# Weights of head pair 0: f32 on the queue of the x tiles, cast by GpSimd

## The diff under test

The three weight tiles of head pair 0 get a buffer `wst` of 12 KB a partition in f32, in memory that the attention uses later. SyncE issues their loads right behind x tile 7. GpSimd waits for them behind its sixth `xnb` (`i == 5`) and casts them with three copies, and TensorE's first projection waits for these copies in place of the DMAs. The count for the next loads into the same weight buffer goes down by one load.

```diff
+        wst = sb(st_a, "wst", 3072, F32)
...
+        s_wl = sem("s_wl")
+        s_wc = sem("s_wc")
...
                 sy.dma_start(out=xt[i % 6][:, :], in_=x_h[row:row + 128, :]).then_inc(s_xl[i % 6], 16)
+                if i == 7:
+                    for k, w_h in enumerate((wq_h, wk_h, wv_h)):
+                        sy.dma_start(out=wst[:, k * 1024:(k + 1) * 1024], in_=w_h[0]).then_inc(s_wl, 16)
...
-                if i == 2:
-                    load_w(0)
+                if i == 5:
+                    ge.wait_ge(s_wl, 48)
+                    for k in range(3):
+                        ge.tensor_copy(out=wqkv[0][:, k * 1024:(k + 1) * 1024],
+                                       in_=wst[:, k * 1024:(k + 1) * 1024]).then_inc(s_wc, 1)
...
                     if met[0] == 0:
-                        te.wait_ge(s_w[0], 48)
+                        te.wait_ge(s_wc, 3)
...
                 if r == 0 and g < NP - 1:
-                    te.wait_ge(s_w[(g + 1) % 2], 48 * ((g + 1) // 2 + 1))
+                    te.wait_ge(s_w[(g + 1) % 2], 48 * ((g + 1) // 2 + (g + 1) % 2))
```

## The computation

```python
def reference(x, Wq, bq, Wk, bk, Wv, bv, Wo, bo, Wr, W1, b1, Wo2, bo2, gamma, beta):
    xn = _layernorm(x)                       # x: 4 x 4096 x 1024, f32
    # attention: 16 heads of 64, full softmax over 4096 keys, then relu and a norm
    Q, K, V = xn @ Wq + bq, xn @ Wk + bk, xn @ Wv + bv
    a = norm(relu(softmax(Q K^T / 8) V @ Wo + bo))
    # one of 8 experts for each token, by argmax of xn @ Wr.T
    f = norm(gelu(xn @ W1[e] + b1[e]) @ Wo2 + bo2 + xn) * gamma + beta
    return x + a + f
```

## The kernel as it stood

| | us |
|---|---|
| time, median of 3 runs | 1702.21 (1699.4 to 1702.54) |
| the profiled execution, its own time | 1701.96 |
| its span on the slowest core (core 3) | 1700.3 |
| spans of the cores of die 0 | 1698.7, 1699.9, 1693.0, 1700.3 |
| spans of the cores of die 1 | 1691.3, 1690.6, 1691.5, 1691.0 |

### Its profile

One profiled execution on the slowest core, in us unless ns is written; L12 is line 12 of the kernel. 1 busy time (PEld: TensorE's weight loads), 2 busy tenths in 40 slices (PEclk: granted clock), 3 DMA queues, 4 the chain that ended last, 5 costly groups with the idle time before them and its releaser, 6 DMA issues.

```text
span 1700.3 us, 43911 instructions; the slowest of 8 cores (1690.6 to 1700.3 us)
## 1 busy us (share of the span) xinstructions
PE 1605.8 (94%) x16133; PEld 965.8 (57%) x16133; DVE 820.1 (48%) x1532; ACT 1274.6 (75%) x1490; POOL 577.9 (34%) x875
## 2 busy tenths in 40 slices
PE   4889999999999999999999998999899999999995
PEld 3665655564565565565555564454666666666662
DVE  5732444664343353453452453467355454546644
ACT  4769999999999999999999999996533332332220
POOL 3433333333333223223222222342444344444310
PEclk8989999999999999999999999999999999999998
DMA  8527668657656556556555558986876566665621
GB/s 233 191 39 138 132 123 146 135 94 117 95 88 93 76 74 93 76 77 89 77 75 75 77 75 151 164 163 201 263 275 216 195 204 219 210 208 189 194 104 48
DMA packets 66805, 233.37 MB, mean 137 GB/s; under 512 B 14944, under 2 KB 17632, under 8 KB 57376
## 3 DMA queue, kind: packets, MB, share of 16 engines
q0 software_dynamic: 51328, 181.72, 51.9%
q1 hardware_dynamic: 14688, 48.44, 9.0%
q10 hardware_dynamic: 576, 0.32, 0.1%
HBM read 293.34 MB, written 96.99 MB: 230 GB/s over the span
## 4 chain that ended last, share of the span: by engine, by line
PE 75%; ACT 14%; issue 4%; DVE 4%; DMA 2%; another core or an unknown queue 0%; ACTq 0%; DVEq 0%; SPq 0%; POOL 0%; POOLq 0%
PE accAB L1104 18%; PE zp L872 14%; PE yp L885 13%; ACT P L1389 13%; PE sc L1093 11%; PE fbAB L984 8%; PE fbAB L991 4%; PE yp L1248 2%; DMA xt<-xseq 2%; PE fbAB L933 1%; PE fbAB L1148 1%; PE yp L912 1%; PE fbAB L940 1%; DVE V L1544 1%; DVE tiny L1556 1%
## 5 line engine op out<-in xcount | busy, mean ns | idle before, releaser
L1389 ACT ACTIVATE P<-sc,tiny 128x1024 bf16<-128x1024 f32 x1024 | 1031.6, 1218 | 11.1 <-PE sc L1093 10.8
L1104 PE MATMUL accAB<-P,V 64*128 64x512 bf16 x4096 | 619.9, 376 | 6.0 <-issue 1.6
L772 POOL DMA_DIRECT2D w1bf<-w_c x512 | 252.4, 494 | 605.7 <-ACT P L1389 600.9
L1093 PE MATMUL sc<-QT,KT 64*128 64x512 bf16 x2048 | 404.0, 378 | 23.1 <-ACT P L1389 16.4
L1298 ACT ACTIVATE hT<-zp,b1s 128x256 bf16<-128x256 f32 (+6 forms) x256 | 118.0, 462 | 234.5 <-PE zp L872 206.7
L872 PE MATMUL zp<-xeT,w1r 128*128 128x256 bf16 (+6 forms) x2048 | 274.8, 279 | 4.5 <-ACT hT L1298 4.4
L1104 PEld LDWEIGHTS accAB<-P,V 64*128 64x128 bf16 x4096 | 225.1, 93 | 79.9 <-issue 29.3
L885 PE MATMUL yp<-wo,hT 128*128 128x512 bf16 x1024 | 257.7, 379 | 0.0
L872 PEld LDWEIGHTS zp<-xeT,w1r 128*128 128x128 bf16 x2048 | 199.6, 98 | 88.0 <-issue 5.6
L1093 PEld LDWEIGHTS sc<-QT,KT 64*128 64x128 bf16 x2048 | 124.8, 93 | 207.9 <-issue 186.3
L984 PE MATMUL fbAB<-xnT,wqkv 64*128 64x512 bf16 (+1 forms) x1664 | 223.0, 335 | 0.8 <-DVE V L1544 0.6
(11 more groups left out here) (200 smaller groups left out, 1220.2 us busy)
## 6 DMA issues: line engine op xcount, KB each, us to landing
w1bf<-w_c POOLq DMA_DIRECT2D x512, 128.0 KB, 3.4
xt<-xseq SPq DMA_DIRECT2D x32, 512.0 KB, 4.6
xr<-xseq SPq DMA_DIRECT2D x16, 512.0 KB, 5.4
wo2bf<-wo_c POOLq DMA_DIRECT2D x64, 128.0 KB, 3.3
wo<-wo2bf SPq DMA_DIRECT2D x16, 512.0 KB, 6.4
res_scr<-rt SPq DMA_DIRECT2D x13, 512.0 KB, 5.1
xn_scr<-xo SPq DMA_DIRECT2D x16, 256.0 KB, 4.6
wqkv<-wq_c POOLq DMA_DIRECT2D x8, 256.0 KB, 4.4
```

Source lines behind the costliest of these rows:

```text
L772: ge.dma_start(out=w1bf[k * 128 + 32 * j:k * 128 + 32 * (j + 1), :], in_=w1_h[k][32 * j:32 * (j + 1)]).then_inc(s_w1c[k % 4], 16)
L1093: ins = te.matmul(sc[n % 2][:, h * 512:(h + 1) * 512], KT[g % 2][h * 64:(h + 1) * 64, c * 128:(c + 1) * 128], QT[g % 2][h * 64:(h + 1) * 6 ...
L1104: return te.matmul(acc[h][:, :], V[(n // 128) % 2][lo:lo + 64, c * 192 + h * 64:c * 192 + h * 64 + 128], P[n % 7][lo:lo + 64, h * 512:(h + ...
L1389: se.activation(out=P[n % 7][:, :], in_=sc[n % 2][:, :], func=AF.Exp, bias=negm[g % 2][:, :], scale=0.125).then_inc(s_P, 1)
```

## Timing with the edit

New time over old: 1.0028, so close to no change.

| | before | after |
|---|---|---|
| median of 20 runs each, us | 1705.16 | 1707.13 |
| ratio after / before, 95% interval | | 1.0028 (1.0015 to 1.0041) |
| profiled execution: time / span of the slowest core, us | 1701.96 / 1700.3 (core 3) | 1711.24 / 1709.6 (core 1) |

The medians also hold some disturbed executions, which the ratio leaves out. So the kernel is 0.28% slower, about 4.8 us, and a ratio of 1 lies outside the interval. 1707.13 us also lies above the predicted range, but about 3 us of its distance from the forecast 1702.0 us are the base's own: the kernel before had a median of 1702.21 us over the three runs known then, and 1705.16 us over twenty.

A forecast was written before the change was run, and what follows sets the result against it. Waits for x tiles were taken to bound the first 45 us, PE the rest. Terms: -0.6 us of DMA saving + 0.5 us of leaking casts, taken as no change: 1702.0 us, range 1698 to 1706.

The forecast's parts named there:

- The chain at the start waits for x tiles, and what is lost there shifts the rest one for one: First 45 us of 1700: the chain waits 4.49 and 11.51 us for x; gains or losses shift everything behind.
- The transfer costs the DMA engines 0.6 us less as f32 than as a cast, and that is a gain in time: First 90 us, DMA: weights cost 5.4 us as cast transfers, about 4.8 us as f32, so 0.6 us saved.
- Placed ahead of tile 8, the stall only moves; the sixth normalised tile stays between 38 and 39 us: Start: the stall moves from about 28 to about 20 us, hardly shrinks; sixth xnb, at 38.55 us before, at 38 to 39.
- The three casts, 3.1 us, fit into GpSimd's idle time and about 0.5 us leaks: GpSimd behind the sixth xnb: three casts of 1.04 us fit with about 1 us to spare; perhaps 0.5 us leaks.
- A way to the faster side: Wait for x from 27.64 us: if software transfers stretched it, half the excess, 3.5 us, goes: 1698.7 us; chance faster 0.22.
- The strongest way to the slower side: First projection: x tiles as late as now, casts add 3.1 us, ScalarE wait about 1 us: 1706 us; chance slower 0.18.

## Afterwards

### Why the prediction was wrong

I forecast no change, 1702.0 us (1698 to 1706), and the kernel became 0.28% slower, interval 0.15 to 0.41%.

**The main cause** is the place of the loads. Issued right behind x tile 7, the 1.5 MB of weights stand ahead of x tile 8, whose statistics on VectorE started at 22.3 to 24.1 us before and at 25.3 to 32.3 us after. With the loads moved back behind tile 11 they started at 22.4 to 24.3 us again, with or without casts. With the early place alone (casts left out, the projections reading zeros) the ratio was already 1.0017 of the 1.0028, and the slowest core ended 3.3 us later than before (1701.1 to 1704.4), where the whole change cost it 5.2 (to 1706.3).

The casts are the rest. Every row of the slowest core has the place ahead: the early place added 2.5 us without casts and 3.1 with them, the casts 1.3 us at the late place and 1.9 at the early one. Held against the kernel before on the same chip they are 3.7 and 3.1 for the place, 2.5 and 1.9 for the casts. Each of these differences has a standard error of 1.2 to 1.7 us or more, though. In the mean of the eight cores the two lie close together, 0.9 us for the place and 0.7 for the casts at either setting of the other, with an error of about 0.4. The ratios agree in order: 0.9995 with neither, 1.0008 with the casts alone, 1.0017 with the early place alone, 1.0028 and 1.0030 with both; their intervals overlap from one step to the next. So that both parts cost is well supported, by the traces above all; how much of the 5.2 us is each one's is not settled.

Point by point:

- *The chain at the start waits for x tiles, and what is lost there shifts the rest one for one.* Right. The first exponential of the attention came 2.2 us later in the mean of the eight cores (114.7 to 116.9), the mean span 2.1 us longer (1694.8 to 1696.9). With the weights left out altogether they fell by 3.6 and 3.4 us. What follows the first exponential hardly changed: in all seven kernels, the changed one twice, mean span less mean first exponential is 1579.6 to 1580.7 us. So the loss is made in the first 120 us.
- *The transfer costs the DMA engines 0.6 us less as f32 than as a cast, and that is a gain in time.* The saving may be there, the gain is not. Over the first 90 us the queues of x and weights together took 63.2% of the engines' time before and 62.2% after, in the mean of the cores, 0.9 us less, with single cores between 61.0 and 64.7%. But with the f32 loads late and no casts the ratio was 0.9995 (0.9980 to 1.0009), and the mean first exponential 115.2 us against 114.7.
- *Placed ahead of tile 8, the stall only moves; the sixth normalised tile stays between 38 and 39 us.* This is the step that failed. It rested on core 3 alone, at 38.55 us. In the mean of the cores the stall did mostly move: the fourth normalised tile came 5.2 us later (25.7 to 30.9), the sixth only 1.3 (37.7 to 39.0). But that 1.3 us is more than the 0.6 us that the cheaper transfer was to save, and on one core of each pair little was made good: core 3's sixth tile came at 42.55 us. The fourth normalised tile cannot be finished before tile 8's statistics, since VectorE takes these first; x tile 12 cannot be requested before the fourth pair has freed its buffer. SyncE issued that request at 22.1 to 23.9 us before and at 28.7 to 35.7 us after. The waits for x on the chain grew from 16.0 us (core 3 before) to 19.2 us (core 1 after).
- *One core stands for all.* This was not written, but assumed. In each pair the core that issued its weight loads first, 0.7 to 1.9 us ahead by its own count, lost little (core 0 had tile 8 at 25.3 us), its partner much (core 1 at 29.9 us). From 15 to 20 us these two moved 388 and 173 GB/s, though core 1 had issued less by then (its DMA engines were busy 55% of that time, core 0's 99%). The spans of a pair lay 3.6 us apart before and 6.2 us after. The slowest core therefore lost 5.2 us (1701.1 to 1706.3) where the mean lost 2.1; in a second set of runs of the same kernel it lost 5.2 us again (1702.3 to 1707.5), and the mean 3.2. With the loads at the same early place but as software loads on their own queue, the slowest core still lost 3.0 us and the spans of a pair stayed 3.6 us apart, though in the trace tile 8 split there too, by 3.4 to 4.5 us against 4.6 to 5.4. So the wide split of the spans needs the x tiles' own queue, by measurement; how the two cores' streams divide the memory, and whether the lead of one core is what decides, is not shown.
- *The three casts, 3.1 us, fit into GpSimd's idle time and about 0.5 us leaks.* The mechanism was right, and the size nearly. From the sixth to the seventh normalised tile (`xnb`) it took 5.5 us in the mean with casts, and with the same loads but no casts 4.6 (late place) or 4.9 (early), so 0.6 to 0.9 us leaks; the other kernels without casts had 4.7 to 5.1, so the size is rough. The casts took 3.0 us. Core 0 after shows it: the sixth starts at 35.87, and the seventh has no idle time before it.

```profile
37.01 3.00 POOL L759 CAST wqkv<-wst 128x1024 bf16<-128x1024 f32 x3
39.96 1.04 POOL L764 CAST xnT<-xtf 128x1024 bf16<-128x1024 f32 x1
40.98 1.20 POOL L753 TENSOR_SCALAR xnb<-xt,rsa,nma 128x1024 bf16<-128x1024 f32 x1
```

- *A way to the faster side: the software transfers are what stretched the 11.51 us wait, 1698.7 us.* It is the transfer that stretches it, not its being software. Without weights the sixth normalised tile started at 33.8 us in the mean, before at 37.7, and with the f32 loads late and no casts at 38.3.
- *The strongest way to the slower side: casts in full on the path, 1706 us.* It came near the time with less than half of the cause. The casts brought 0.7 us of the mean span and 1.3 to 2.5 us of the slowest core, not their full 3.0; the place, which it left out, brought 0.9 and 2.5 to 3.7 us.

### What to carry to other kernels

A bulk load put into the queue of a ring of buffers can be paid by the next tile behind it, and again by the requests that this tile's late consumption holds back. Try such a load as late as its first use allows; here it mattered more where it stood than which queue carried it or in which type. Only two places were compared, with one size of ring. When the metric is the slowest of several cores, read the start of the next stage on every core: here the mean moved by 2 us and the slowest by 5. GpSimd time that fits between two tiles on average still leaks where it stands ahead of an operation of the same engine that the next tile needs.

### What the runs showed of the hardware

In the bursts at the start the two cores of a pair together moved about as much whichever had the larger share, as far as stretches that each core counts from its own first instruction can be added: 388 + 173 = 561, 306 + 248 = 554 and 222 + 320 = 542 GB/s in the three stretches from 15 to 30 us of cores 0 and 1 after. Two other pairs gave 518 to 579 in these stretches, cores 2 and 3 were less even (460, 519, 620). The Trainium skill, page "HBM Reference", section "Specifications (TRN2)", says that the two cores of a pair share one memory domain, and gives about 358 GB/s for each with both streaming. The sharing agrees with these rows; half of a pair's sum, 230 to 310 GB/s, lies under that figure, and for these bursts the measurement decides. From 15 to 20 us, where core 1 moved 173 GB/s, its DMA engines were busy only 55% of the time, so not all of that unevenness is a matter of sharing. I had not expected 2 us between the first `xnb` of two cores (12.1 and 14.1 us) to stand beside 6.8 us at the first exponential (112.6 and 119.4); in the second profile of the same kernel it was 1.8 us (12.3 and 14.1) and 4.4 us.

The granted clock of TensorE was 1.00 on core 1 from 25 to 30 us, where PE was busy 1.66 us of 5, and 0.52 (near 1.2 GHz, the lower level) from 30 to 35 us, after that idle stretch. Core 1's transposes (line 1065) took 1.94 us for eight at 33.47 us, and 1.06 at 37.41.
